# A GpSimd mask that waits for VectorE's multiplication, in a gated delta rule layer on one Trainium2 core

## The chip, the cores and the metric

The kernel runs on one core of one Trainium2 chip. The metric is the device time of one execution in microseconds; of the kernel before there are three runs, and their median is quoted. The engines are TensorE (PE in the profile; PEld is its weight loads), VectorE (DVE), ScalarE (ACT), GpSimd (POOL) and SyncE (SP), which here only issues DMAs.

## The reference

The input is x of shape 2 x 1024 x 256. One layer of a gated delta rule is computed, then a layer norm, a linear layer and a second layer norm:

- x is projected to queries and keys (16 heads of 128) and values and gates z (32 heads of 128); queries, keys and values pass a causal convolution of 4 taps and silu. Two value heads share one key head. Queries and keys are L2-normalised.
- Each head has a state of 128 x 128. At each token the state is multiplied by exp(g), the error delta = (v - state k) * beta is formed, k delta is added to the state, and the output is state q.
- The output of each head is multiplied by rsqrt(mean(out^2) + eps), by a weight and by silu(z), and projected back to 256 columns.
- x + that is layer-normed; then y = LN(y + y W^T scale + bias).

```python
state = state * jnp.exp(g_t)[..., None, None]
kv_mem = jnp.einsum('bhkv,bhk->bhv', state, k_t)
delta = (v_t - kv_mem) * b_t[..., None]
state = state + k_t[..., None] * delta[..., None, :]
out = jnp.einsum('bhkv,bhk->bhv', state, q_t)
...
core_n = core * lax.rsqrt(var + EPS) * norm_w
```

All is in fp32.

## The kernel before, in words

The recurrence is computed in chunks of 128 tokens. One item is one key head and one chunk, with four units in it (2 batches x 2 value heads); there are 16 x 8 = 128 items. Within a chunk the token by token recurrence becomes products with a triangular 128 x 128 matrix per unit, which has to be inverted: its 16 x 16 diagonal blocks by GpSimd, then the larger blocks by products on TensorE.

Work is pipelined over slots, written out by hand. `slots` calls a `body` for each engine, first for the three warm-up slots t = -3 to -1 and then in two nested loops, four slots to an iteration of the inner one (`for r in range(RING)`). In slot t each engine works on several items: on m1 = t + 3 (projections, convolution, keys), on mb = t + 2 (the block solve), on m2 = t + 1 and on m3 = t (the state, the output). Engines have no common clock; each runs its own program in order, and semaphores tie them together. `wait(engine, s, value)` leaves a wait out if its value is a number of at most 0.

What GpSimd does in a slot, in order: nkr and nk (L909, L912), inverse norms of the keys; the mask of the row sums (L916): gm = gr + never, where gr holds the running sums of the log decays of item m1 as rows, copied to all partitions by SyncE's DMA, and never is a constant with -1e30 where the partition index exceeds the column index and 0 elsewhere; then the block solve of item mb (L931 to L949), 30 small operations on 32 partitions that begins with a wait for the transfer of the tile lanes; last rstd (L954), the inverse root for the output's norm of item m3.

What VectorE does in a slot, in order: vn (L757, the sum of two tiles for the inverse), the taps of the convolution (L740) with si (L760), og (L826, output by weight and gate), dl (L769), the silu products (L747), os + bank (L779), the state (L791), a chain of small operations tq, rec, bp, wk, var (L786 to L805), kd (L808), four times mp (L815), the multiplication of the output by its norm (L820, os = os * rstd), which counts d_on, and acc (L832), the addition of the projected output of an earlier item. os and rstd of L820 lie in SBUF, and so do the inputs of bp, wk, var and of the mask L916. acc, vn, mp and og read one tile in PSUM and one in SBUF.

What TensorE does around it: two projections (L338), then it waits for d_on and multiplies by the state (L344, `times_state`), waits for d_vn and does small products (L385, L386), the second half of L344, the transposition of os (L487), which waits for d_on too, and so on to the products of dl (L332), L449 (transposes the keys), L458, L466, the output projection (L495) and the last small products (L356).

ScalarE reads gm at the end of its slot (L637, dec = exp(gm + bias)). SyncE issues in each slot the fetch of gr, the write of m_rows from mp, the reads and writes that carry the diagonal blocks to 32 partitions (lanes) and back (from_lanes, tu), and the zeroing of mp's blocks.

The semaphore d_on: a memset of os in the beginning counts it to 1, and the multiplication of item k counts it to k + 2.

Of the kernel before, what the change touches and what calls it, by code (L numbers as in the profile page):

```python
# [44 lines left out]
def build(nc, xwin, xtok, wall, wab, dtb, alog, normw, wout, fw, fscale, fbias, const, out):  # L45
    ctx = ExitStack()
    with ctx:
# [106 lines left out]
        def wait(eng, s, value):  # L154

            if isinstance(value, int) and value <= 0:
                return
            eng.wait_ge(s, value)

        def bc(ap, at, n):  # L160

            v = ap.unsqueeze(at)
            shape = list(v.shape)
            shape[at] = n
            return v.broadcast_to(shape)

        def by_batch(ap):
            return ap.rearrange("p (b v) -> p b v", b=NB)

        def slots(eng, body):  # L170

            for t in range(-AHEAD, 0):
                body(t, t % RING, t + AHEAD, None)
            with eng.Fori(0, KH) as kh:
                with eng.Fori(0, NC // RING) as lap:
                    for r in range(RING):
                        body(kh * NC + lap * RING + r, r, lap * RING + r + AHEAD, (kh, lap))
# [718 lines left out]
        @block.gpsimd  # L896
        def _(pool):
            steps = 2 + 2 * (BLK - 2)

            def body(t, r, cx, loop):  # L900
                steady = not isinstance(t, int)
                m1, mb, m3 = t + AHEAD, t + 2, t
                r1, rb, r3 = (r + AHEAD) % RING, (r + 2) % RING, r


                if steady or mb >= 0:

                    pool.wait_ge(d_tq, mb + 1)
                    nc.gpsimd.tensor_tensor(nkr[:], tq[:, rb, 0:NB], half[:, 0:NB], ALU.pow).then_inc(g_nkr, 1)  # L909
                    pool.wait_ge(g_nkr, mb + 1)  # L910
                    wait(pool, a_vt, U * mb)
                    nc.gpsimd.tensor_tensor(by_batch(nk[:]), bc(nkr[:], 2, NV), by_batch(si[:, rb, 5, :]), ALU.mult).then_inc(g_nk, 1)  # L912

                pool.wait_ge(rows_in, 16 * (m1 + 1))
                wait(pool, a_dec, 4 * m1)
                nc.gpsimd.tensor_tensor(gm[:], gr[:, (r + 1) % 2].rearrange("p (u i) -> p u i", u=U), bc(never, 1, U),  # L916
                                        ALU.add).then_inc(g_gm, 1)
                if steady or mb >= 0:


                    pool.wait_ge(lanes_in, 16 * (mb + 1))
                    wait(pool, blocks_via, 32 * mb)
                    done = 0

                    def own():
                        pool.wait_ge(g_step, steps * mb + done)

                    low = cst[0:LANES, C_LOW:C_END].rearrange("p (a b) -> p a b", a=BLK)
                    all1 = bc(cst[0:LANES, C_ONE:C_ONE + BLK], 1, BLK)
                    one = cst[0:LANES, C_ONE:C_ONE + BLK]  # L930
                    nc.gpsimd.tensor_tensor(tl[:, 0], lanes[:].rearrange("p a b -> p b a"), low, ALU.mult).then_inc(g_step, 1)  # L931
                    done += 1
                    own()
                    diagonal = tl[:, 0].rearrange("p a b -> p (a b)")[:, 0::BLK + 1]
                    nc.gpsimd.tensor_tensor(diagonal, one, one, ALU.mult).then_inc(g_step, 1)
                    done += 1
                    for j in range(1, BLK - 1):
                        n = BLK - 1 - j
                        part = prod[:, 0:n * j].rearrange("p (i c) -> p i c", i=n)
                        own()  # L940
                        nc.gpsimd.tensor_tensor(part, bc(lanes[:, j, j + 1:], 2, j), bc(tl[:, 0, j, 0:j], 1, n),  # L941
                                                ALU.mult).then_inc(g_step, 1)
                        done += 1
                        own()
                        nc.gpsimd.tensor_tensor(tl[:, 0, j + 1:, 0:j], tl[:, 0, j + 1:, 0:j], part,  # L945
                                                ALU.subtract).then_inc(g_step, 1)
                        done += 1
                    own()
                    nc.gpsimd.tensor_tensor(tl[:, 1], tl[:, 0].rearrange("p a b -> p b a"), all1, ALU.mult).then_inc(g_blk, 1)  # L949


                if steady:
                    pool.wait_ge(d_var, m3 + 1)
                    nc.gpsimd.tensor_tensor(rstd[:], var[:], mhalf[:], ALU.pow).then_inc(g_rstd, 1)  # L954

            slots(pool, body)

            part = NC * NB // 2

            def inverse_root(after, h):  # L960
                pool.wait_ge(f_eps, 2 * after + h + 1)
                v = lrs[:, part * h:part * (h + 1)]
                nc.gpsimd.tensor_tensor(v, v, nhalf[:, 0:part], ALU.pow).then_inc(f_rs, 1)

            inverse_root(0, 0)
            inverse_root(0, 1)
            for c in range(NC):

                pool.wait_ge(f_t, c + 1)
                nc.gpsimd.tensor_tensor(acc[:, (c + 1) % NC], acc[:, (c + 1) % NC], bc(brow[:], 1, NB),  # L970
                                        ALU.add).then_inc(f_b, 1)
                if c == NC // 2:
                    inverse_root(1, 0)
            inverse_root(1, 1)
# [60 lines left out]
```

## Time and profile before

| what | value |
|---|---|
| median of 3 runs | 2629.11 us (2628.61 to 2630.21) |
| the profiled execution, its own time | 2629.19 us |
| its span, first to last instruction | 2627.1 us |
| mean granted TensorE clock, as a share of 2.4 GHz | 0.994 |
| instructions | 78626 |
| DMA | 406620 packets, 120.91 MB, mean 46 GB/s |

The page of the profile gives the busy time of each engine as a share of the span; "x" is followed by a number of instructions. In the timelines each row is one instruction, or several of a line merged ("x8"), with its start, its duration in us, the engine, the line of the kernel, and what it writes and reads; in brackets stands how long the engine had been idle before it and what ended that. Matmul ends are modelled, so their starts are the ones to compare.

### The profile page before, as it was taken

To read this page: it belongs to the slowest core of one execution; us is meant where nothing else is said; L and a number is where in the kernel's file an instruction comes from. 1 tells how busy PE (TensorE), PEld (TensorE's weight loads), DVE (VectorE), ACT (ScalarE), POOL (GpSimd) and SP (SyncE) were. 2 spreads that over 40 slices of the span, in tenths; PEclk is the share of its full clock that TensorE was granted. 3 is DMA by queue.
4 is the path that set the end of the run, shared out by engine and by line. 5 is a ranking of instruction groups with operands and counts; after the bars stand their busy time and mean duration, and the time that the engine had idled before them with its cause. 6 is when DMAs were issued, how large, how long until landed. Compare 5 with 4: busy or idle time off the path is not lost.

```text
span 2627.1 us, 78626 instructions
## 1 busy us (share of the span) xinstructions
PE 2535.3 (97%) x23918; PEld 2125.7 (81%) x23918; DVE 2197.2 (84%) x5343; ACT 1550.4 (59%) x5335; POOL 1692.0 (64%) x4565
## 2 busy tenths in 40 slices
PE   4799999999999999999999999999999999999996
PEld 3688888888888888888888888888888888888885
DVE  3788888888888888888888888888888888888888
ACT  2566666656666566665666666656666566665662
POOL 0666666666666666666666666666666666666664
PEclk9999999999999999999999999999999999999998
DMA  3221121211212121121212112121211212122121
GB/s 125 43 51 39 40 51 39 49 43 35 53 39 49 43 46 41 39 50 43 46 41 52 37 42 46 41 51 39 52 35 41 51 38 52 41 43 46 38 49 39
DMA packets 406620, 120.91 MB, mean 46 GB/s; under 512 B 307064, under 2 KB 384712, under 8 KB 406344
## 3 DMA queue, kind: packets, MB, share of 16 engines
q1 hardware_dynamic: 401992, 103.76, 18.3%
q10 hardware_dynamic: 4608, 16.91, 1.7%
q8 instruction: 9, 0.15, 0.0%
q14 instruction: 11, 0.09, 0.0%
HBM read 71.35 MB, written 44.90 MB: 44 GB/s over the span
## 4 chain that ended last, share of the span: by engine, by line
PE 89%; DMA 4%; DVE 3%; issue 2%; ACT 1%; POOL 0%; SPq 0%; ACTq 0%; POOLq 0%; DVEq 0%
PE bank L338 19%; PE bank L332 12%; PE bank L344 10%; PE bank L422 10%; PE bank L356 10%; PE bank L495 7%; PE bank L385 4%; DMA wh<-wall 4%; PE bank L458 3%; PE bank L398 3%; PE bank L414 3%; PE bank L487 2%; PE bank L449 2%; PE bank L466 2%; PE bank L386 1%
## 5 line engine op out<-in xcount | busy, mean ns | idle before, releaser
L945 POOL TENSOR_TENSOR tl<-tl,prod 32x14 f32<-32x14 f32 (+6 forms) x1820 | 533.0, 293 | 142.5
L941 POOL TENSOR_TENSOR prod<-lanes,tl 32x14 f32<-32x14 f32 (+6 forms) x1820 | 487.9, 268 | 142.6
L338 PE MATMUL bank<-xw,wh 128*128 (+1 forms) x2096 | 534.4, 397 | 20.1 <-issue 8.0
L338 PEld LDWEIGHTS bank<-xw,wh 128*128 128x128 f32 x2096 | 376.1, 189 | 92.4 <-issue 17.4
L740 DVE SCALAR_TENSOR_TENSOR cv<-bank,wh,cv 128x256 f32<-128x256 f32 x786 | 366.4, 480 | 59.1 <-ACT cv L563 49.7
L931 POOL TENSOR_TENSOR tl<-lanes,cst 32x256 f32<-32x256 f32 x130 | 109.5, 843 | 445.6 <-DMA lanes<-m_rows 445.6
L563 ACT ACTIVATE ckq<-bank,wh 128x256 f32<-128x256 f32 x262 | 124.0, 473 | 409.1 <-PE bank L338 409.1
L740 DVE SCALAR_TENSOR_TENSOR ckq<-bank,wh,ckq 128x256 f32<-128x256 f32 x786 | 353.7, 478 | 6.7 <-ACT ckq L563 2.1
L344 PE MATMUL bank<-state,kq 128*128 128x256 f32 x1024 | 286.1, 402 | 1.9 <-DVE os L820 1.8
L422 PE MATMUL bank<-xw,wh 128*128 (+1 forms) x1048 | 260.9, 390 | 0.0
L495 PE MATMUL bank<-wo,og 128*128 128x256 f32 x1032 | 245.8, 381 | 0.9 <-DVE og L826 0.9
L568 ACT ACTIVATE uf<-bank 64x256 f32<-64x256 f32 (+1 forms) x384 | 170.4, 444 | 94.3 <-PE bank L386 91.1
L779 DVE TENSOR_TENSOR os<-os,bank 128x512 f32<-128x512 f32 x128 | 88.0, 687 | 164.6 <-PE bank L332 164.6
L344 PEld LDWEIGHTS bank<-state,kq 128*128 128x128 f32 x1024 | 175.8, 189 | 59.0 <-DVE os L820 34.9
L815 DVE SCALAR_TENSOR_TENSOR mp<-bank,bp,dec 128x256 f32<-128x256 f32 x524 | 217.3, 477 | 0.0
L820 DVE TENSOR_TENSOR os<-os,rstd 128x512 f32<-128x512 f32 x128 | 213.1, 1665 | 0.0
L422 PEld LDWEIGHTS bank<-xw,wh 128*128 128x128 f32 x1048 | 187.0, 188 | 30.7
L495 PEld LDWEIGHTS bank<-wo,og 128*128 128x128 f32 x1032 | 187.1, 191 | 21.5 <-issue 1.1
L916 POOL TENSOR_TENSOR gm<-gr,cst 128x512 f32<-128x512 f32 x131 | 166.1, 1268 | 53.8 <-DMA gr<-g_rows 53.8
L608 ACT ACTIVATE zs<-bank 128x512 f32<-128x512 f32 x131 | 78.2, 597 | 172.2 <-PE bank L422 172.2
L954 POOL TENSOR_TENSOR rstd<-var,mhalf 128x4 f32<-128x4 f32 x128 | 130.2, 1017 | 76.1 <-DVE var L805 76.1
L625 ACT ACTIVATE junk<-bank 128x128 f32<-128x128 f32 x524 | 137.5, 277 | 51.1 <-PE bank L449 51.1
(132 smaller groups left out, 5986.5 us busy)
## 6 DMA issues: line engine op xcount, KB each, us to landing
gr<-g_rows SPq DMA_DIRECT2D x132, 256.0 KB, 3.3
m_rows<-mp SPq DMA_DIRECT2D x130, 256.0 KB, 2.3
mp<-cst SPq DMA_DIRECT2D x1040, 4.0 KB, 1.8
tu<-from_lanes SPq DMA_DIRECT2D x1032, 8.0 KB, 1.8
wh<-wall ACTq DMA_DIRECT2D x16, 776.0 KB, 6.3
from_lanes<-tl SPq DMA_DIRECT2D x258, 32.0 KB
lanes<-m_rows SPq DMA_DIRECT2D x130, 32.0 KB, 1.9
wo<-wout ACTq DMA_DIRECT2D x16, 256.0 KB, 2.7
```

Source lines behind the costliest of these rows:

```text
L332: last = nc.tensor.matmul(bank(g, U, P)[:, u], left(u), right(u), start=True, stop=True)
L338: last = nc.tensor.matmul(bank(g, NB, WIN), w[:, n, k, :], xw[:, cx, k, :, :], start=k == 0, stop=k == KT - 1)
L344: last = nc.tensor.matmul(bank(g, NB, 2 * P)[:, b], kq[:, r3, b, n, :], state[:, b].rearrange("p v d -> p (v d)"), start=True, stop=True)
L356: last = nc.tensor.matmul(ps[g % 8][h, HB * (U * n + u):HB * (U * n + u + 1)], left(u, h), right(u, h), start=True, stop=True)
L422: last = nc.tensor.matmul(zb[:, v], w[:, 4 + v, k, :], xw[:, cx, k, :, TAPS - 1:WIN], start=k == 0, stop=k == KT - 1)
L495: last = nc.tensor.matmul(bank(22, NB, HID)[:, b], og[:, NV * b + v], wo[:, v, :], start=v == 0, stop=v == NV - 1)
L568: nc.scalar.activation(dst, src, ACT.Copy, scale=scale).then_inc(done, 1)
L740: nc.vector.scalar_tensor_tensor(dst, bank(g, NB, WIN)[:, :, i:i + P], taps[:, TAPS * n + i:TAPS * n + i + 1], dst, ALU.mult, ALU.add).the ...
L815: nc.vector.scalar_tensor_tensor(mp[:, r1, u], bank(20, 4, P)[:, 2 * (u // NV):2 * (u // NV) + 2], bp[:, u:u + 1], bc(dec[:, u], 1, 2), AL ...
L820: nc.vector.tensor_tensor(os_[:], os_[:], bc(rstd[:], 2, P), ALU.mult).then_inc(d_on, 1)
L941: nc.gpsimd.tensor_tensor(part, bc(lanes[:, j, j + 1:], 2, j), bc(tl[:, 0, j, 0:j], 1, n), ALU.mult).then_inc(g_step, 1)
L945: nc.gpsimd.tensor_tensor(tl[:, 0, j + 1:, 0:j], tl[:, 0, j + 1:, 0:j], part, ALU.subtract).then_inc(g_step, 1)
```

## The change

GpSimd gets one more wait ahead of the mask: that d_on has reached m3 + 1, so that the multiplication of item m3 - 1 is done. That is the last multiplication ahead of this slot in VectorE's program. Nothing else is changed.

```diff
                 pool.wait_ge(rows_in, 16 * (m1 + 1))
                 wait(pool, a_dec, 4 * m1)
+                wait(pool, d_on, m3 + 1)
                 nc.gpsimd.tensor_tensor(gm[:], gr[:, (r + 1) % 2].rearrange("p (u i) -> p u i", u=U), bc(never, 1, U),
                                         ALU.add).then_inc(g_gm, 1)
```

## Rows read from the trace of the kernel before

**Rows 1.** The page, busy time of each engine, share of the span, instructions

```profile
PE 2535.3 (97%) x23918; PEld 2125.7 (81%) x23918; DVE 2197.2 (84%) x5343; ACT 1550.4 (59%) x5335; POOL 1692.0 (64%) x4565
```

**Rows 2.** Waits, whole run: engine, line, waited for: us in total, times, longest

```profile
PEld bank L385 <- issue: 57.4, 128, 0.5
...
PEld bank L344 <- DVE os L820: 34.9, 96, 0.9
...
PE bank L344 <- DVE os L820: 1.8, 8, 0.5
```

**Rows 3.** Tile os, whole run: count, ns min/median/max, first and last start

```profile
L820 DVE TENSOR_TENSOR os<-os,rstd x128: 682/1650/1760, 119.1 to 2580.0; 128x512 f32<-128x512 f32 x128
```

**Rows 4.** Timeline of a slot in which TensorE waits at L344

```profile
1204.21 2.04 PE L338 MATMUL bank<-xw,wh 128*128 x8
1204.30 1.27 POOL L916 TENSOR_TENSOR gm<-gr,cst 128x512 f32<-128x512 f32 x1
1204.45 1.66 DVE L820 TENSOR_TENSOR os<-os,rstd 128x512 f32<-128x512 f32 x1
...
1206.04 0.67 DVE L832 TENSOR_TENSOR acc<-acc,bank 128x512 f32 x1
1206.17 0.73 PEld L344 LDWEIGHTS bank<-state,kq 128*128 128x128 f32 x4 [0.34 <-DVE os L820]
1206.17 1.13 PE L344 MATMUL bank<-state,kq 128*128 128x256 f32 x4
...
1206.64 0.67 DVE L757 TENSOR_TENSOR vn<-tu,bank 128x512 f32<-128x512 f32 x1
...
1207.38 0.22 PEld L385 LDWEIGHTS bank<-vn 64*64 64x64 f32 x4 [0.48 <-issue]
...
1208.00 3.63 SPq L269 DMA_DIRECT2D tu<-from_lanes  x8
...
1208.46 1.13 PE L344 MATMUL bank<-state,kq 128*128 128x256 f32 x4
...
1209.16 0.85 POOL L931 TENSOR_TENSOR tl<-lanes,cst 32x256 f32<-32x256 f32 x1 [3.59 <-DMA lanes<-m_rows]
...
1214.96 1.05 PE L332 MATMUL bank<-dl,uf 128*128 128x128 f32 x8
```

**Rows 5.** Timeline of a slot in which TensorE comes late to L338

```profile
2212.07 2.03 PE L338 MATMUL bank<-xw,wh 128*128 x8 [0.40 <-DMA wh<-wall]
...
2213.95 1.02 PE L344 MATMUL bank<-state,kq 128*128 128x256 f32 x4
...
2214.90 0.33 PE L385 MATMUL bank<-vn 64*64 64x64 f32 x4
...
2215.97 0.92 PE L344 MATMUL bank<-state,kq 128*128 128x256 f32 x3
```

**Rows 6.** Timelines, VectorE and GpSimd at the end of three slots

```profile
755.59 0.85 POOL L949 TENSOR_TENSOR tl<-tl,cst 32x256 f32<-32x256 f32 x1
...
756.00 0.46 DVE L798 SCALAR_TENSOR_TENSOR bp<-rec,si 128x4 f32<-128x4 f32 x1
...
758.86 1.72 DVE L820 TENSOR_TENSOR os<-os,rstd 128x512 f32<-128x512 f32 x1
...
1165.68 1.65 DVE L820 TENSOR_TENSOR os<-os,rstd 128x512 f32<-128x512 f32 x1
...
1181.57 0.85 POOL L949 TENSOR_TENSOR tl<-tl,cst 32x256 f32<-32x256 f32 x1
1182.38 0.16 DVE L798 SCALAR_TENSOR_TENSOR bp<-rec,si 128x4 f32<-128x4 f32 x1
...
1185.02 1.75 DVE L820 TENSOR_TENSOR os<-os,rstd 128x512 f32<-128x512 f32 x1
...
1200.74 0.85 POOL L949 TENSOR_TENSOR tl<-tl,cst 32x256 f32<-32x256 f32 x1
```

**Rows 7.** The line of mp: count, ns min/median/max, first and last start

```profile
L815 DVE SCALAR_TENSOR_TENSOR mp<-bank,bp,dec x524: 473/476/485, 66.5 to 2579.6; 128x256 f32<-128x256 f32 x175
```

## The prediction

> **What bounds the kernel now.** I read the page of the profile first, then the waits of the whole run, then the timeline of single slots, because the kernel repeats one slot 128 times. The page has TensorE's matmuls busy for 97% of the span, its weight loads for 81%, VectorE for 84%, GpSimd for 64% [rows 1]. So TensorE is the engine to look at, and the question is whether anything still makes it wait. The waits say yes: its weight loads for L344 waited for VectorE's output multiplication L820 in 96 slots, 34.9 us in all, and before L385 the load queue stood for another 57.4 us in 128 slots [rows 2]. In the matmul column the same wait for L820 is only 1.8 us [rows 2], which gives a rival below.
>
> The output multiplication is the odd one in the view of its tile: 682 ns at least, 1650 in the median, with first and last start at 119.1 and 2580.0 [rows 3]. The mean slot is (2580.0 - 119.1) / 127 = 19.38 us. The timeline of one slot shows why the multiplication is slow [rows 4]. The mask starts at 1204.30 and ends at 1205.57; the multiplication, both of whose inputs are in SBUF, starts 0.15 us behind it and ends at 1206.11, that is 0.54 us after the mask's end. It stood until the mask was through. TensorE then starts L344 at 1206.17, 0.06 us after the multiplication. VectorE's next two, acc (L832) and vn (L757), end at 1207.31, 1.20 us after the multiplication, and TensorE's load for L385 starts at 1207.38, 0.07 us after vn. So today the path goes mask, multiplication, acc, vn, L385, and TensorE is held twice in a slot.
>
> **The change, part by part.** It adds one wait to GpSimd and no work. It counts d_on to m3 + 1; a memset gives the first count, so the wait is for the multiplication of item m3 - 1, the one that today runs under this mask (in the first slot it is met already, and in the last there is no mask beside it: 127 pairs).
>
> VectorE: the multiplication needs 0.68 us, its minimum [rows 3], where it took 1.66 [rows 4]: it ends 0.97 us earlier, at 1205.13 on the shown clock, and with it acc and vn, which end at 1206.34 instead of 1207.31.
>
> TensorE: how short the stretch can be when nothing holds it is seen in a slot where it came late for another reason [rows 5]. From L338 to the second group of L344, the held slot takes 1208.46 - 1204.21 = 4.25 us and the free one 2215.97 - 2212.07 = 3.90 us. That is 0.35 us a slot, and it is less than VectorE gains, because L338's eight matmuls must be done first: L344 cannot start before 1204.21 + 1.88 = 1206.09, L385 not before 1204.21 + 2.83 = 1207.04. Vn at 1206.34 is 0.63 us ahead of that, counting the 0.07 us to the load. With 96 slots held at L344 [rows 2] this is 96 x 0.35 = 33.6 us; the mean wait of these 96, 0.36 us, is 0.02 above the shown 0.34, which adds 2. The other 32 slots give nothing worth counting. The ceiling is 36 us, a mean slot of 19.38 - 36/128 = 19.10 us.
>
> GpSimd: the mask starts after 1205.13 and ends at about 1206.5, 0.9 us later than now. Queued behind it is the block solve (L931), which stands for the lanes transfer until 1209.16 after 3.59 us idle [rows 4]; 2.7 us of that cover are left, so the delay costs nothing. If the cover were gone, 0.9 us would go into each solve. ScalarE reads the mask only for dec, late in the slot, and SyncE's fetch of the next row sums counts a mask of the slot before. Neither is held. Nothing moves past a queue; no DMA is added.
>
> SyncE: its transfers hang on mp, which ends as the multiplication starts, so they stay while TensorE comes 0.35 us earlier. The last tu issue ends at 1211.63 and TensorE's L332, which waits for these blocks, starts at 1214.96 [rows 4]. Some 3.3 us for the landing, 3.0 after the change: no wait.
>
> VectorE and GpSimd at the slot's end: this is what is late next. The last operation of the solve (L949) ends shortly before VectorE's bp (L798), which again reads two SBUF tiles. In a usual slot L949 ends at 1182.42 and bp starts at 1182.38, taking 0.16 us; where a late transfer pushed the solve back, bp took 0.46 us and ended with L949, and the multiplication came 2.42 us after L949's end [rows 6]. The start of L949 goes with the multiplication of the slot before (1182.42 - 1165.68 = 16.74 us from that start to L949's end), while bp goes with TensorE, 0.35 us earlier. So bp will now meet L949. That closes a loop that TensorE can't shorten: 16.74 + 2.42 = 19.16 us a slot. In some slots the solve is shorter, 1201.59 - 1185.02 = 16.57 us, a loop of 18.99 [rows 6]. The delay may pile up over slots until the 0.63 us of cover are used, and then TensorE waits for vn again. The mean slot then lies between 19.10 (no loop binds) and 19.16. I take a mean of 19.13, as the loop's two kinds average close to TensorE's own slot and they disturb each other: (19.38 - 19.13) x 127 = 31 us, from 31.8 rounded down, which is what I subtract. Its bounds are 28 and 36.
>
> Sum: the profiled execution took 2629.19 us, 0.08 above the median of 2629.11, so no correction: 2629 - 31 = **2598 us**.
>
> Weighing the two busy figures: by matmul busy time TensorE is full, by the load queue it has gaps of 0.34 and 0.48 us in each held slot [rows 2, 4]. The Trainium skill, "Perfetto Trace Analysis", section Identifying the Most-Contended Engine, says that matmul busy time is a poor measure of how near TensorE is to its limit and that the share of weight loads is the one to use. By the first figure the sum would be about 2627, by the second the one above; the slot timings of rows 4 and 5 side with the second.
>
> **The rivals.**
>
> A, slower: the mask now runs beside acc and vn, and if it held these as it holds the multiplication, the wait would have moved, not gone. Price: acc would end at 1205.73, the mask run to 1207.0, vn be done 0.54 us after it, at 1207.54, against 1207.31 now: 0.23 us x 127 = 29 us, 2658 us. It decides once vn loses more than the 0.97 us won. For it: only tiles of this size show the block, and no row has the mask beside acc. Against it: mp, which like acc reads one PSUM and one SBUF tile, overlaps the mask's first 0.15 to 0.2 us in nearly every slot and is never over 485 ns, with a median of 476 [rows 7]. Chance 0.05. The rule that bears on it is in the Trainium skill, "SBUF — State Buffer", section Who interferes with whom: an instruction of VectorE with two SBUF inputs contends with a GpSimd instruction that reads SBUF, one with at most one SBUF input doesn't. By that rule A would not occur, and the trace agrees as far as mp's 485 ns reaches.
>
> B, no change: TensorE is full, as its 97% [rows 1] has it, the gaps in the load queue are only loads that could have come earlier, and 1.8 us is all [rows 2]; or the count is off by one and the wait always met. 2627 to 2629 us. Against it: the two slots of rows 4 and 5 differ by 0.35 us in the starts of matmuls, not of loads; and the count of m3 + 1, read against the memset's 1, names the multiplication that the trace shows under the mask. Chance 0.05.
>
> C, half the gain: the loop through the solve is longer than I hold it to be, because with bp, wk and var all meeting L949, and the solve's operations meeting VectorE's silu products at another phase, each turn loses 0.1 us more: 19.26 us, 2629 - 0.12 x 127 = 2614 us. For it: the late slot of rows 6. Against it: there the 0.30 us that bp lost had come down to 0.22 at the multiplication (2.86 us after bp's start, against 2.64). Chance 0.10.
>
> **How the numbers follow.** The forecast has 0.80. Its own range is 2591 to 2605: the ceiling of 36 us and 2 more where late slots gain double, and on the other end the loop at 19.19. To keep 8 in 10 with room for part of C, I give 2590 to 2610. What a measurement of this kernel can tell from no change is 0.2%, 5.3 us. Faster by more than this: forecast and C, 0.90. The same: B and a tail of C, 0.06. Slower: 0.04, from A, as one part in five of A would end within the bound.
>
> **What would show it.** Right: L820 at some 0.68 us in 127 slots; the mask starting just after its end; the waits of TensorE for L820 gone or a few us; the load queue's stop before L385 down from 0.45 us a slot to about 0.35; acc and vn at 0.67 us still; bp lengthened in many slots, up to 0.46 us; solve idle before L931 down by about 0.9 us. Wrong: acc or vn over 1 us (A); L344 to L385 unchanged with L820 short (B); L385 still starting 0.07 us after vn in most slots, with bp late (C).

## The result, and the profile after

The changed kernel takes 2587.28 us (median of 4 runs, 2586.75 to 2587.50) against 2629.26 us: ratio 0.984, 95% interval 0.9823 to 0.9857. That is 42 us less where 31 were forecast, and below the stated range of 2590 to 2610. Its profiled span is 2585.2 us. From the first to the last output multiplication it goes from 119.0 to 2538.5, 2419.5 us, against 2460.9 [rows 3]: 41.4 of the 42 us are in the slots.

The page of the kernel after, busy time of each engine:

```profile
PE 2510.6 (97%) x23918; PEld 2131.3 (82%) x23918; DVE 2101.2 (81%) x5343; ACT 1550.6 (60%) x5335; POOL 1692.1 (65%) x4565
```

TensorE still shows 97%, of a shorter span: read by that figure, nothing changed. VectorE is busy for 96 us less, which is no less work but less standing.

The waits of the kernel after, whole run (engine, line, waited for: us in total, times, longest); GpSimd's lines stand one further down than before:

```profile
POOL tl L932 <- DMA lanes<-m_rows: 320.0, 130, 5.1
...
POOL gm L917 <- DVE os L820: 110.0, 126, 1.0
...
PEld bank L385 <- issue: 42.4, 128, 0.3
```

TensorE's waits at L344 for L820, 34.9 us in 96 slots before [rows 2], are gone from this list. The load queue stops 0.33 us before L385 and not 0.45. The mask now waits for the multiplication, 0.87 us a time, and the solve's wait for its transfer has shrunk from 445.6 us (the page's figure before) to 320.0, by 0.97 us a slot: GpSimd paid the new wait out of an old one. One more line of before has no counterpart after, this one:

```profile
PE bank L338 <- DMA wh<-wall: 4.6, 16, 0.4
```

One slot of the kernel after, timeline, the stretch of [rows 4]:

```profile
1239.95 0.85 POOL L950 TENSOR_TENSOR tl<-tl,cst 32x256 f32<-32x256 f32 x1
...
1240.07 0.76 DVE L798 SCALAR_TENSOR_TENSOR bp<-rec,si 128x4 f32<-128x4 f32 x1
...
1242.48 2.04 PE L338 MATMUL bank<-xw,wh 128*128 x8
...
1243.22 0.68 DVE L820 TENSOR_TENSOR os<-os,rstd 128x512 f32<-128x512 f32 x1
...
1243.82 0.68 DVE L832 TENSOR_TENSOR acc<-acc,bank 128x512 f32 x1
...
1243.99 1.27 POOL L917 TENSOR_TENSOR gm<-gr,cst 128x512 f32<-128x512 f32 x1 [0.75 <-DVE os L820]
...
1244.36 1.02 PE L344 MATMUL bank<-state,kq 128*128 128x256 f32 x4
1244.42 0.68 DVE L757 TENSOR_TENSOR vn<-tu,bank 128x512 f32<-128x512 f32 x1
...
1245.31 0.20 PEld L385 LDWEIGHTS bank<-vn 64*64 64x64 f32 x4 [0.33 <-issue]
1245.31 0.33 PE L385 MATMUL bank<-vn 64*64 64x64 f32 x4
...
1246.38 1.13 PE L344 MATMUL bank<-state,kq 128*128 128x256 f32 x4
```

The multiplication takes 0.68 us, the mask runs beside acc and vn and neither is slowed, and TensorE goes from L338 to the second L344 in 1246.38 - 1242.48 = 3.90 us, the free slot's time [rows 5]. But vn ends at 1245.10, only 0.21 us before the load for L385: in this slot bp stood behind the solve's last operation, 0.76 us instead of 0.16 [rows 6].

Where the 42 us came from can be added up over all slots of the two timelines. The times are means from start to start. From TensorE's first L338 matmul to the transposition of os (L487) the mean was 5.147 us and is 4.869: 0.278 x 128 = 35.6 us. From the last small products (L356) to L338 it was 1.179 us and is 1.133: 0.046 x 128 = 5.9 us. No other part of the slot moved by 0.01 us. The first term is the ceiling of the prediction. The second is not in it, and it is the line of the waits shown above: once in 8 slots the weights wh for the next head are loaded during the slot before TensorE needs them, and before the change TensorE waited for them. The issues of gr and wh and the matmul that reads wh, in the timeline of the kernel before:

```profile
2205.28 0.36 SPq L223 DMA_DIRECT2D gr<-g_rows  x1
...
2205.49 0.35 ACTq L620 DMA_DIRECT2D wh<-wall  x1
...
2212.07 0.70 PE L338 MATMUL bank<-xw,wh 128*128 x2 [0.40 <-DMA wh<-wall]
```

and of the kernel after:

```profile
2170.04 0.35 ACTq L620 DMA_DIRECT2D wh<-wall  x1
...
2170.78 0.36 SPq L223 DMA_DIRECT2D gr<-g_rows  x1
...
2176.16 1.15 PE L338 MATMUL bank<-xw,wh 128*128 x4
```

Before, SyncE's fetch of gr (256 KB) went out 0.2 us ahead of ScalarE's wh (776 KB) in all 16 cases; after, 0.4 to 0.7 us behind it. The fetch hangs on SyncE's chain, which starts with mp on VectorE: in all 16 cases, before and after, it goes out 12.76 to 12.81 us after the end of the last mp. The load hangs on TensorE's progress: it goes out 8.22 or 8.23 us after the start of the last L344, before and after. From the end of mp to the load it was 12.98 us and is 12.28 in the mean, so TensorE and with it the load have moved 0.7 us ahead of SyncE's chain in these slots. The median from the issue of wh to its landing goes from the page's 6.3 us to 4.3:

```profile
wh<-wall ACTq DMA_DIRECT2D x16, 776.0 KB, 4.3
```

L338 came 6.47 us after the issue of wh in the mean of the 16 cases before, and 6.12 after: 0.35 x 16 = 5.7 us, about the 5.9 of the sum above.

### The profile page after: what moved, and what is told of

Same layout as the page of the kernel before. It is cut to its first block, busy times and chain, and to the rows that moved or that the text cites. A ratio compares the mean times of both kernels' runs of the same rounds, so it can differ in the third digit from the quotient of the medians.

```text
span 2585.2 us, 78722 instructions
## 1 busy us (share of the span) xinstructions
PE 2510.6 (97%) x23918; PEld 2131.3 (82%) x23918; DVE 2101.2 (81%) x5343; ACT 1550.6 (60%) x5335; POOL 1692.1 (65%) x4565
## 4 chain that ended last, share of the span: by engine, by line
PE 96%; DVE 2%; issue 1%; ACT 0%; DMA 0%; POOL 0%; SPq 0%; POOLq 0%; DVEq 0%; ACTq 0%
PE bank L338 20%; PE bank L332 14%; PE bank L356 11%; PE bank L422 10%; PE bank L344 10%; PE bank L495 9%; PE bank L458 4%; PE bank L385 4%; PE bank L398 3%; PE bank L414 3%; PE bank L487 2%; PE bank L449 2%; PE bank L466 2%; PE bank L386 1%; PE bank L305 1%
## 5 line engine op out<-in xcount | busy, mean ns | idle before, releaser
L942 POOL TENSOR_TENSOR prod<-lanes,tl 32x14 f32<-32x14 f32 (+6 forms) x1820 | 517.8, 285 | 142.5
L946 POOL TENSOR_TENSOR tl<-tl,prod 32x14 f32<-32x14 f32 (+6 forms) x1820 | 500.5, 275 | 142.6
L338 PE MATMUL bank<-xw,wh 128*128 (+1 forms) x2096 | 534.5, 397 | 15.5 <-issue 7.9
L338 PEld LDWEIGHTS bank<-xw,wh 128*128 128x128 f32 x2096 | 374.5, 189 | 88.5 <-issue 10.7
L344 PE MATMUL bank<-state,kq 128*128 128x256 f32 x1024 | 275.9, 392 | 0.0
L344 PEld LDWEIGHTS bank<-state,kq 128*128 128x128 f32 x1024 | 183.4, 189 | 30.4
L826 DVE SCALAR_TENSOR_TENSOR og<-bank,nw,zs 128x512 f32<-128x512 f32 x129 | 96.9, 751 | 124.7 <-PE bank L487 124.7
L637 ACT ACTIVATE dec<-gm,si 128x128 f32<-128x128 f32 x524 | 167.0, 400 | 0.0
```

What stands on the lines that cost most here:

```text
L338: last = nc.tensor.matmul(bank(g, NB, WIN), w[:, n, k, :], xw[:, cx, k, :, :], start=k == 0, stop=k == KT - 1)
L344: last = nc.tensor.matmul(bank(g, NB, 2 * P)[:, b], kq[:, r3, b, n, :], state[:, b].rearrange("p v d -> p (v d)"), start=True, stop=True)
```

## The experiments

Each kernel was timed in 5 rounds beside the kernel before on the same chip. "Stretch" is the time from the first to the last output multiplication in the profiled execution. Three chips were used, so the ratios are what compares all rows: the median of the kernel before was 2626.91 us beside the first three rows and "solve + 1", 2628.04 beside the last two, and 2627.55 beside the others.

| run | median us | ratio (95% interval) | stretch us |
|---|---|---|---|
| wh first, no mask wait | 2625.70 | 0.9995 (0.9986 to 1.0004) | 2457.7 |
| mask wait, gr first | 2589.90 | 0.9861 (0.9846 to 0.9876) | 2422.7 |
| mask first | 2587.94 | 0.9852 (0.9837 to 0.9867) | 2422.0 |
| mask wait, solve + 1 | 2590.99 | 0.9864 (0.9849 to 0.9879) | 2422.5 |
| mask wait again | 2587.84 | 0.9851 (0.9836 to 0.9866) | 2419.7 |
| mask wait, solve + 2 | 2588.85 | 0.9856 (0.9841 to 0.9871) | 2420.2 |
| mask wait, two memsets | 2634.63 | 1.0024 (1.0015 to 1.0034) | 2466.8 |
| mask wait, one memset | 2593.44 | 0.9871 (0.9856 to 0.9886) | 2425.0 |
| mask after vn | 2587.77 | 0.9843 (0.9829 to 0.9856) | 2419.8 |
| mask first, wh first | 2588.76 | 0.9851 (0.9836 to 0.9866) | 2419.9 |

### The order of the two transfers

Theory 1 says that the order gave 6 us, but only because the mask's hold was gone. It was tried in both kernels. First in the kernel before, where squared_m is 4 * mb + 1 (the counting of it is left out here):

```diff
+                wait(sp, a_ss, squared_m)
                 wait(sp, g_gm, masked_m)
                 sp.wait_ge(rows_in, rows_m)
                 log_decays(t + AHEAD + 1, r % 2)
```

> The kernel before, with one edit: SyncE issues the fetch of gr (256 KB) only once ScalarE has counted the first key square of that slot, so behind the weight load wh (776 KB, once in 8 slots) and not 0.2 us ahead of it. Theory 1 (order of two transfers, hidden before): wh lands in some 4.3 us instead of 6.3, TensorE's waits for wh (4.6 us in 16 times) go, but in those slots TensorE is then held by VectorE's multiplication as in the others, so the time stays: 2629 us, at most 1 us less. Rival (the order is worth 6 us in itself, whatever the mask does): 2623 us.

Measured: ratio 0.9995, interval 0.9986 to 1.0004, so between 3.7 us faster and 1.1 us slower; the stretch is 3.2 us shorter. The waits of this kernel (its lines are one further down) have no entry for wh, and this one:

```profile
PEld bank L345 <- DVE os L821: 37.4, 112, 0.9
```

The slots held by the multiplication went from 96 to 112, by the 16 that used to wait for wh. The wait for wh was gone and the next one took a part of its place: over all slots of the two timelines, the way from L356 to L338 got 5.5 us shorter in sum, and the way from L338 to L487 2.3 us longer. So some 3 us were not hidden in the kernel before, which the measured times neither show nor exclude; the full 6 us of the rival are outside the interval. Then in the changed kernel, the fetch put ahead of the last zeroing DMA (fetch_next holds the fetch of gr and its two waits; that it now counts one slot further on is left out here):

```diff
                     for p in range(NBLK):
+                        if p == NBLK - 1:
+                            fetch_next()
                         own = slice(BLK * p, BLK * (p + 1))
```

> The changed kernel (with the wait), with one edit: the last of the eight zeroing DMAs is issued behind the fetch of gr, so that gr goes out some 0.2 us ahead of the weight load wh, as it does in the kernel before. Theory 1: wh lands in 6.3 us again, TensorE waits for it 16 times some 0.35 us, and the time is 2587 + 5.7 = 2593 us. Rival (the 6 us that the change brought beyond the 36 of the multiplication's hold have another source): 2587 us, with no wait for wh.

Measured: 2589.90 us, a stretch 3.0 us longer than that of the changed kernel run again (2419.7); the intervals of the two ratios overlap. The mechanism is there: gr goes out some 0.3 us ahead of wh, wh lands in 6.2 us, and TensorE waits for it again, by the list of waits in 7 slots. One of them:

```profile
1255.49 0.37 SPq L223 DMA_DIRECT2D gr<-g_rows  x1
...
1255.82 0.35 ACTq L628 DMA_DIRECT2D wh<-wall  x1
...
1262.17 0.70 PE L346 MATMUL bank<-xw,wh 128*128 x2 [0.16 <-DMA wh<-wall]
```

The size is about half of what was expected. L338's matmuls (L346 in this kernel) came 6.34 us after the issue of wh in the mean, 0.22 later than the 6.12 of the changed kernel and not 0.35: 0.22 x 16 = 3.5 us. The edit put gr 0.34 us ahead of wh in the mean where the kernel before had 0.20, and wh landed 0.16 us sooner than there (6.17 against 6.33 in the mean), about as much as is missing. So this run recovers only 3 of the 6 us.

Two runs made for other questions complete it. In the kernel with the mask first (below), gr went out 0.19 us ahead of wh in one of the 16 cases and 0.38 us or more behind it in the other 15; in that one case wh landed after 6.41 us and L338 came 6.55 us after its issue, in the others wh landed after 4.5 us at most and L338 came after 6.12. And in the kernel with two memsets (below), the order turned back without any edit to a DMA, and the wait came back with it.

### What has to be kept apart: the mask and the multiplication

Without any wait, the mask was moved to the head of GpSimd's slot, ahead of nkr and nk:

```diff
+                pool.wait_ge(rows_in, 16 * (m1 + 1))
+                wait(pool, a_dec, 4 * m1)
+                nc.gpsimd.tensor_tensor(gm[:], ...)
                 if steady or mb >= 0:
                     pool.wait_ge(d_tq, mb + 1)
                     ...
-                pool.wait_ge(rows_in, 16 * (m1 + 1))
-                wait(pool, a_dec, 4 * m1)
-                nc.gpsimd.tensor_tensor(gm[:], ...)
```

> The kernel before without the new wait; GpSimd does the mask first in the slot, ahead of nkr and nk, so that it starts some 0.9 us earlier and meets the multiplication for only the last 0.2 us. Theory 1 (what costs is the time that VectorE's multiplication stands behind the mask, and TensorE has over 0.4 us of slack behind it): the multiplication takes 0.7 to 0.9 us and the time is that of the changed kernel, 2587 to 2589 us. Rival (the new order, mask behind the multiplication, is what counts): over 2600 us.

Measured: 2587.94 us, ratio 0.9852. The multiplication in the timeline, at the end of the earlier mask:

```profile
1300.81 1.27 POOL L907 TENSOR_TENSOR gm<-gr,cst 128x512 f32<-128x512 f32 x1
...
1301.88 0.75 DVE L820 TENSOR_TENSOR os<-os,rstd 128x512 f32<-128x512 f32 x1
```

The multiplication now meets only the mask's last 0.2 us. It takes 0.75 us and the gain is the same. The wait is one way to part the two; it is their overlap that cost. In the kernel before, the 127 multiplications that overlap a mask took 1.62 to 1.76 us, and the only one that overlaps none took 0.682. With both cures and without the wait:

> The kernel before with both cures and without the new wait: the mask goes first in GpSimd's slot, and SyncE fetches gr behind the weight load wh. Theory 1: TensorE is held neither by the multiplication nor by wh, its slot is 19.00 us, and the time is that of the changed kernel within 0.1%, ratio 0.984 to 0.986: there is nothing more to be had here, since TensorE's own 19.00 us are the bound. Rival (a wait adds something of its own, or gr behind wh matters in more slots): a ratio under 0.983.

Measured: 2588.76 us, 0.9851. The mask put still later:

```diff
-                wait(pool, d_on, m3 + 1)
+                wait(pool, d_vn, m3 + 1)
```

> The changed kernel, but the mask waits for vn of the item (d_vn) instead of for the output multiplication, so it starts some 1.2 us later still and runs beside the convolution taps and not beside acc and vn. Theory 1 (only two SBUF inputs on VectorE meet the mask, and the mask has over 2 us of cover before the block solve): acc and vn stay at 0.67 us, the small copy si (two SBUF inputs) may stand up to 1 us behind the mask, where VectorE has idle time before og: same time as the changed kernel, ratio 0.984 to 0.986. Rival (the mask beside acc and vn had cost something that the changed kernel's 2587 us hide): faster than the changed kernel by over 0.2%, ratio under 0.983.

Measured: 2587.77 us, 0.9843. Here the mask meets si, the small copy with two SBUF inputs. The line of si, count, ns min/median/max, first and last start:

```profile
L760 DVE TENSOR_TENSOR si<-sc x131: 174/1141/1150, 56.9 to 2522.2; 128x28 f32 x128, 128x28 f32<-128x28 f32 x3
```

A copy of 174 ns stands for 1141, as the multiplication did, and it costs nothing, since VectorE has idle time before og: its wait there shrinks from 124.7 us in the changed kernel to 13.7 in this one. In the changed kernel acc and vn, which overlap the mask with one SBUF input each, never take more than 0.69 us:

```profile
L832 DVE TENSOR_TENSOR acc<-acc,bank x129: 675/680/689, 119.6 to 2544.4; 128x512 f32 x128, 128x512 f32<-128x512 f32 x1
...
L757 DVE TENSOR_TENSOR vn<-tu,bank x128: 675/681/682, 100.0 to 2520.7; 128x512 f32<-128x512 f32 x128
```

The Trainium skill, "SBUF — State Buffer", section Who interferes with whom, has both halves of this: two SBUF inputs contend with a GpSimd instruction that reads SBUF, one doesn't. The trace agrees, with 1141 against 174 ns for si and 682 ns at most for vn. None of the three versions differs from the changed kernel's time by more than the measurement can tell.

### How much of VectorE's gain TensorE can use

VectorE's chain was delayed again, by memsets of an unused tile (0.485 us each) between the multiplication and acc. They are work added; nothing of the computation is left out.

```diff
                     nc.vector.tensor_tensor(os_[:], os_[:], bc(rstd[:], 2, P), ALU.mult).then_inc(d_on, 1)
+                    for n in range(2):
+                        nc.vector.memset(fill[:, n], 0.0)
                     add_output(m3, loop[1] * RING + r)
```

> The changed kernel with two memsets of an unused tile (0.485 us each, 0.97 in all) on VectorE between the output multiplication and acc, so that vn comes as late as in the kernel before, though the mask no longer runs under the multiplication. Theory 1 (of the 42 us, 36 are TensorE's wait for VectorE's chain, and it has nothing to do with where the mask itself stands): the slot is 19.33 us again and the time is that of the kernel before, less at most 1 us: ratio 0.997 to 1.001. Rival (the two engines running beside each other costs in other ways too, so that part of the gain stays): ratio under 0.995.

> The changed kernel with one memset of an unused tile (0.485 us) on VectorE between the output multiplication and acc. Theory 1 (TensorE reaches L385 0.43 us after vn in most slots, so VectorE was given more than it can use): only some 0.05 us a slot is lost, 2 to 8 us in all, ratio 0.985 to 0.987. Rival (a straight line between none and two memsets): half of the gain is lost, ratio 0.992.

Measured: two memsets give 2634.63 us, ratio 1.0024, all of the gain lost and 7 us more; one gives 2593.44 us, 0.9871, at the edge of what was expected. The timeline with two (the lines stand one further down):

```profile
1226.78 0.68 DVE L821 TENSOR_TENSOR os<-os,rstd 128x512 f32<-128x512 f32 x1
1227.52 1.02 DVE L823 MEMSET fill<- 128x512 f32 x2
...
1229.01 0.67 DVE L758 TENSOR_TENSOR vn<-tu,bank 128x512 f32<-128x512 f32 x1
...
1229.75 0.22 PEld L386 LDWEIGHTS bank<-vn 64*64 64x64 f32 x4 [0.72 <-issue]
1229.78 0.33 PE L386 MATMUL bank<-vn 64*64 64x64 f32 x4 [0.35 <-issue]
```

The load for L385 (here L386) starts 0.07 us after vn again, with the mask nowhere near the multiplication. Vn ends 1229.68 - 1226.78 = 2.90 us after the multiplication's start, against 2.86 [rows 4], and the mean slot is 2466.8 / 127 = 19.42 us against 19.38. So the hold of TensorE is rebuilt with the mask away from the multiplication: the path is VectorE's chain into L385. And the other part of the change turned back by itself. With TensorE later against SyncE's chain, gr went out 0.13 to 0.19 us ahead of wh in all 16 cases, wh took 6.4 us to land, and TensorE waited for it in each. The line of waits:

```profile
PE bank L339 <- DMA wh<-wall: 6.6, 16, 0.7
```

With one memset gr is still behind wh, by 0.20 to 0.38 us, and there is no such line. Over all slots, the second memset made the way from L338 to L487 34 us longer in sum and the way from L356 to L338 8 us longer, so it undid both terms of the change. The ratio is over the expected bound of 1.001, by some 4 us. Against the kernel before, the first of these ways is 3.3 us longer in sum (vn comes 0.04 us later) and the second 2.2 us, by the longer waits for wh. The run with one memset says that the first half of the delay costs 6 us and the second 41, of which 8 are the order of the transfers: VectorE got more than TensorE can use.

### The loop through the block solve

The prediction took 5 us off the ceiling because bp would stand behind the solve's last operation and so lengthen a loop of 18.99 to 19.16 us. One more operation was put into the solve of the changed kernel:

```diff
                     nc.gpsimd.tensor_tensor(diagonal, one, one, ALU.mult).then_inc(g_step, 1)
                     done += 1
+                    own()
+                    nc.gpsimd.tensor_tensor(diagonal, one, one, ALU.mult).then_inc(g_step, 1)
+                    done += 1
```

> The changed kernel with one operation more in the block solve (the diagonal is set to one twice), some 0.29 us. Theory 1 (a loop multiplication, mp, lanes transfer, solve, L949, bp, mp closes at 18.99 us, just under TensorE's 19.00, because bp stands behind L949): the loop becomes 19.28 us, TensorE's slot follows it, and the time is 2587 + (19.28 - 19.05) x 127 = 2616 us, with TensorE's waits at L385 for vn back. Rival (the block of bp is harmless at this size, since GpSimd has 0.38 us idle before rstd): 2587 us.

Measured: 2590.99 us, 3 us more (the intervals of the two ratios overlap), not 29. Theory 1 falls in this form. The timeline of a slot (L953 is the solve's last operation):

```profile
1241.68 0.16 DVE L798 SCALAR_TENSOR_TENSOR bp<-rec,si 128x4 f32<-128x4 f32 x1
1241.88 0.16 DVE L801 TENSOR_TENSOR wk<-bp,si 128x4 f32<-128x4 f32 x1
1241.89 0.86 POOL L953 TENSOR_TENSOR tl<-tl,cst 32x256 f32<-32x256 f32 x1
1241.96 0.81 DVE L805 SCALAR_TENSOR_TENSOR var<-sso,eq 128x4 f32<-128x4 f32 x1
...
1244.86 0.67 DVE L820 TENSOR_TENSOR os<-os,rstd 128x512 f32<-128x512 f32 x1
```

The last operation has slipped behind bp and wk and holds var. The multiplication starts 1244.86 - 1242.75 = 2.11 us after its end, where behind a held bp it was 2.42 [rows 6]. The way from the solve's end to the multiplication got shorter by about as much as the solve got longer, and the loop stayed within 0.1 us of its length. This gave theory 2, that the loop limits itself, and two more operations to try it:

> The changed kernel with two operations more in the block solve (the diagonal is set to one three times), some 0.57 us. With one more, the slot grew from 19.00 only to 19.04 us, as L949 then slipped behind bp and wk and held var instead, and the multiplication came 2.11 us after its end and not 2.42. Theory 2 (the loop through the solve limits itself: an L949 that starts behind var holds nothing any more, so the delay at the multiplication never passes 0.55 us): 19.04 to 19.15 us a slot, 2591 to 2605 us. Rival (from here the loop grows by all that the solve grows): 19.33 us a slot, 2591 + 37 = 2628 us.

Measured: 2588.85 us, below even the expected 2591. Bp and the multiplication in three slots on end, with the solve's last operation of the second:

```profile
917.48 0.76 DVE L798 SCALAR_TENSOR_TENSOR bp<-rec,si 128x4 f32<-128x4 f32 x1
...
920.64 0.68 DVE L820 TENSOR_TENSOR os<-os,rstd 128x512 f32<-128x512 f32 x1
936.49 0.20 DVE L798 SCALAR_TENSOR_TENSOR bp<-rec,si 128x4 f32<-128x4 f32 x1
...
936.81 0.17 DVE L805 SCALAR_TENSOR_TENSOR var<-sso,eq 128x4 f32<-128x4 f32 x1
...
937.05 0.84 POOL L953 TENSOR_TENSOR tl<-tl,cst 32x256 f32<-32x256 f32 x1
...
939.14 0.68 DVE L820 TENSOR_TENSOR os<-os,rstd 128x512 f32<-128x512 f32 x1
955.50 0.75 DVE L798 SCALAR_TENSOR_TENSOR bp<-rec,si 128x4 f32<-128x4 f32 x1
...
958.65 0.68 DVE L820 TENSOR_TENSOR os<-os,rstd 128x512 f32<-128x512 f32 x1
```

Bp is held in one slot and free in the next; the multiplications are 18.50 and 19.51 us apart, 19.00 in the mean, which is TensorE's own slot. When the solve's last operation comes so late that it starts behind var, nothing of VectorE's chain stands, the multiplication is early, and the next solve with it. The linear rival's 2628 us is far off.

Last, the changed kernel without an edit, for the runs with two operations more in the solve and with the memsets to stand against on one chip:

> The changed kernel once more, unedited, so that the others of this call stand beside it on the same chip. Both theories: ratio 0.984 to the kernel before, and between the first and the last output multiplication 2419.5 us.

Measured: 2587.84 us, ratio 0.9851, stretch 2419.7 us.

## Why the prediction was wrong, by its own steps

- **VectorE, the multiplication.** Right: 0.68 us instead of 1.66. Acc and vn follow it unslowed, so rival A didn't occur.
- **TensorE, the ceiling of 36 us.** Right. The slots give 35.6 us, the free slot's 3.90 us is now every slot's, and rival B (the matmul figure of 97%) is out. Neither busy share told the size of the gain: the matmuls' stayed at 97% and the loads' went from 81 to 82%. The Trainium skill, "Perfetto Trace Analysis", section Identifying the Most-Contended Engine, which was weighed there for the share of weight loads, names beside it the share of the peak rate that the matmuls reach; that second figure was not worked out.
- **GpSimd, nothing.** Right. 0.97 us a slot came out of the solve's wait for lanes.
- **SyncE, "no wait".** This step failed, and it is the larger miss: 5.9 of the 11 us between forecast and result. It followed SyncE's transfers only to their own reader (tu to L332), and saw that TensorE comes 0.35 us earlier against them. It didn't ask what that shift does to transfers of another queue. TensorE's progress sets ScalarE's load of wh, SyncE's chain sets gr, and their order turned round in the 16 slots where it matters: 5.9 us. The wait for wh stood in the trace, in a row that the prediction itself showed as its free slot [rows 5], and was taken as fixed. TensorE's part has the same hole: of "the other 32 slots", which were to give nothing worth counting, the 16 that waited for wh gave 0.35 us each.
- **The loop through the solve, minus 5 us.** This term was mis-sized: it is 0. Bp does meet the solve's last operation as forecast, in most of the slots, and it takes up to 0.76 us where 0.46 was named, but no TensorE wait results: the load for L385 never comes less than 0.2 us after the end of vn (0.07 in the kernel before), and from L338 to the second group of L344 all slots but one take 3.9 us. The line of bp in the kernel after, count, ns min/median/max, first and last start:

```profile
L798 DVE SCALAR_TENSOR_TENSOR bp<-rec,si x131: 161/456/761, 65.4 to 2535.6; 128x4 f32<-128x4 f32 x131
```

  In a plain slot of the kernel after, the solve ended about 16.57 us after the multiplication's start, not 16.74, which closes the loop at 18.99 us against TensorE's 19.00; and the longer solves show that the loop doesn't grow with it. That the loop would have cost nothing at 16.74 too is read from those runs; it wasn't run by itself. Rival C took the same path further and is out.

The sum would have been 2629 - 36 - 6 = 2587 us.

## What to carry to other kernels

Two engines that run beside each other without a semaphore between them can still hold each other. Look for an instruction whose median is far from its minimum (1650 against 682 ns) and for what runs over it; a wait that orders the two is then a gain, if the waiting engine has idle time further on. When an edit shifts one engine against another, list every transfer that each of the two sets off, and check which pairs change their order. A small wait in the trace may be hidden in part by the next one, and is worth its full time only once that other is gone.

## What the runs showed of the hardware that was not expected

- The order of issue of two transfers from different queues, 0.2 us one way or 0.4 to 0.7 us the other, moved the landing of the larger (776 KB) from 6.3 to 4.3 us. Over the 192 such loads of all profiles, the 49 with the other transfer (256 KB) ahead landed after 5.6 to 6.7 us, the 143 with it behind after 3.9 to 5.0.
- A chain through two engines that hold each other doesn't lengthen in step with the work in it. Adding some 0.3 and 0.6 us to the solve gave 19.07 and 19.06 us a slot in the mean, against 19.05 without, since a later start changes which instruction is held (bp, var, or none).
- A two-input copy of 174 ns stood for 1141 ns behind a mask of 1.27 us without any effect on the end.
